# Self-attention stage: one order of operations for all engines, replaced by an order for each engine

**Profiler page.** The page is one execution under the profiler, slowest core; times in us unless marked ns, Lnnn a source line. Parts: engine busy times, 40 slices in busy tenths (PEclk is TensorE's granted clock), DMA queues, the critical chain, the costliest instruction groups (busy, mean ns, idle before and its releaser), DMA issues.

```text
span 1292.8 us, 18439 instructions
## 1 busy us (share of the span) xinstructions
PE 1131.1 (87%) x6378; PEld 679.5 (53%) x6378; DVE 749.5 (58%) x1301; ACT 675.6 (52%) x1448; POOL 456.4 (35%) x396
## 2 busy tenths in 40 slices
PE   3688888888888888899999985959999999897996
PEld 2555666665556666677666653623333433453454
DVE  3566666666666666446665633367866975665001
ACT  2466666666666666434444431326755756565221
POOL 3355565655555555422322216120110111223012
PEclk9899999999999999999999987958966977999998
DMA  4311111111111111200100000251303020220000
GB/s 118 65 33 34 34 33 33 34 33 33 34 33 34 33 33 34 58 1 1 42 1 2 2 1 0 66 135 25 82 9 74 1 45 19 57 56 1 1 16 17
DMA packets 34282, 44.02 MB, mean 34 GB/s; under 512 B 10287, under 2 KB 16751, under 8 KB 34192
## 3 DMA queue, kind: packets, MB, share of 16 engines
q1 hardware_dynamic: 33184, 39.33, 13.0%
q0 software_dynamic: 1008, 3.53, 0.9%
HBM read 18.40 MB, written 7.66 MB: 20 GB/s over the span
## 4 chain that ended last, share of the span: by engine, by line
PE 59%; issue 15%; DVE 11%; ACT 6%; POOL 4%; SPq 2%; DMA 1%; POOLq 0%; ACTq 0%; DVEq 0%
PE out_bank L798 9%; PE score_pair L780 7%; PE out_bank L969 6%; PE score_pair L1020 5%; PE pt_bank L787 5%; PE pt_bank L948 4%; DVE nmax L1337 3%; PE proj_bank L761 2%; PE score_pair L925 2%; PE proj_bank L767 2%; ACT arena L1179 2%; PE score_pair L827 2%; PE out_bank L844 2%; PE proj_bank L817 2%; DVE arena L1474 2%
## 5 line engine op out<-in xcount | busy, mean ns | idle before, releaser
L651 POOL TENSOR_TENSOR arena<-arena,rden 128x1024 f32<-128x1024 f32 x128 | 242.2, 1893 | 236.3 <-DVE rden L1341 236.3
L1179 ACT ACTIVATE arena<-score_pair,nmax 128x512 f32<-128x512 f32 x256 | 173.6, 683 | 175.6 <-DVE nmax L1337 174.9
L1337 DVE TENSOR_REDUCE nmax<-score_pair 128x2 f32<-128x1024 f32 x128 | 156.1, 1220 | 176.1 <-PE score_pair L780 176.0
L1404 DVE TENSOR_REDUCE nmax<-score_pair 128x2 f32<-128x1024 f32 (+1 forms) x160 | 179.4, 1136 | 69.1 <-PE score_pair L925 51.7
L787 PE MATMUL pt_bank<-ident,arena 128*128 128x128 f32 x1024 | 147.7, 277 | 40.8 <-DVE pt_sb L1344 40.8
L787 PEld LDWEIGHTS pt_bank<-ident,arena 128*128 128x128 f32 x1024 | 116.6, 141 | 109.9 <-issue 71.6
L780 PE MATMUL score_pair<-k_turn,split 128*128 128x512 f32 x512 | 150.8, 418 | 7.6 <-DMA k_turn<-split 7.6
L1252 ACT ACTIVATE arena<-pt_bank 128x512 f32<-128x512 f32 (+1 forms) x214 | 122.3, 596 | 65.5 <-PE pt_bank L948 27.1
L798 PE MATMUL out_bank<-pt_sb,v_sb 128*64 128x512 f32 x512 | 124.0, 603 | 13.9 <-ACT pt_sb L1183 13.9
L925 PE MATMUL score_pair<-k_turn,split 32*128 32x512 f32 x256 | 99.4, 553 | 14.8 <-issue 8.8
L780 PEld LDWEIGHTS score_pair<-k_turn,split 128*128 128x128 f32 x512 | 95.4, 197 | 26.2 <-issue 8.5
(11 more groups left out here) (221 smaller groups left out, 1970.9 us busy)
## 6 DMA issues: line engine op xcount, KB each, us to landing
k_turn<-split SPq DMA_DIRECT2D x128, 128.0 KB, 2.4
split<-rows_q SPq DMA_DIRECT2D x96, 64.0 KB
rows_q<-dense SPq DMA_DIRECT2D x16, 256.0 KB, 2.0
k_turn<-rows_k SPq DMA_DIRECT2D x48, 64.0 KB
rows_k<-dense SPq DMA_DIRECT2D x8, 256.0 KB, 3.3
x<-in_x SPq DMA_DIRECT2D x4, 256.0 KB, 3.5
wo_sb<-in_L_xattn_wo POOLq DMA_DIRECT2D x2, 512.0 KB, 5.2
arena<-in_L_xattn_w POOLq DMA_DIRECT2D x1, 1024.0 KB, 6.6
```

Of the source, the lines that this page charges most:

```text
L651: nc.gpsimd.tensor_tensor(pair, pair, bcast(inverse, [P, 2, S]), ALU.mult).then_inc(deep_probs, 1)
L1179: nc.scalar.activation(probs_deep[:, a, n, :], score_bank[n % 4], ACT.Exp, bias=nmax[:, a, n:n + 1], accum_out=den[:, a, n:n + 1]).then_in ...
L1337: nc.vector.reduce_max(nmax[:, a, n - 1:n + 1], score_pair[n // 2 % 2][:, :, :], AX.X, negate=True).then_inc(deep_max, 1)
L1404: nc.vector.reduce_max(dst, src, AX.X, negate=True).then_inc(top_ready, 1)
```

**Timings so far.**

- median of 3 runs: 1288.66 us
- the profiled execution's own time: 1294.67 us
- its span in the profile: 1292.8 us
- mean granted TensorE clock: 0.934
- PE busy: 1131.1 us (87%)
- DVE busy: 749.5 us (58%)
- ACT busy: 675.6 us (52%)
- POOL busy: 456.4 us (35%)

**Reference program.**

```python
h = _layernorm(x, g1, b1)
x = _attention(h, h, wq1, wk1, wv1, wo1, bo1) + x
# _attention, per batch and head:
q = (x @ wq).reshape(B, Sq, N_HEADS, D_HEAD)
k = (cond @ wk).reshape(B, Sk, N_HEADS, D_HEAD)
v = (cond @ wv).reshape(B, Sk, N_HEADS, D_HEAD)
scale = D_HEAD ** (-0.5)
attn = jnp.einsum('bqhd,bkhd->bhqk', q, k) * scale
attn = jax.nn.softmax(attn, axis=-1)
out = jnp.einsum('bhqk,bkhd->bqhd', attn, v).reshape(B, Sq, N_HEADS * D_HEAD)
return out @ wo + bo
```

**Change tried.** The one list is replaced by four, DEEP_PE, DEEP_ACT, DEEP_DVE and DEEP_POOL, each walked by its own engine. What each operation computes, and the tiles it reads and writes, stay as they were; only the order in which an engine comes to it differs, and with it how far the steps overlap. Two waits follow the new orders: the projections, which share one bank, wait for the reader of whatever projection came before them in TensorE's order, and the exponential waits for another count of turned blocks. The output projection is woven behind the last step's transposes, and the last norms are placed per engine.

```diff
@@ -163,30 +163,32 @@
     27: "O8", 28: "O9", 29: "O10", 30: "O11", 31: "U2", 32: "N2", 33: "Y2"}
 
 
-DEEP_STEP = """S0@0 S1@0 T6@2 R3@1 T7@2 QP0@-1 QH0@-1 S2@0 S3@0 T0@1 PV1@2 QS0@-1 T1@1 KP0@-1 OC0@2 KH0@-1
-    S4@0 S5@0 R0@0 T2@1 KS0@-1 T3@1 T4@1 R1@0 WS0@-2 S6@0 S7@0 VP0@0 PV0@1 VC0@0 T5@1 R2@0"""
-DEEP_POST = "O0 O1 O2 O3 U0 O4 O5 N0 O6 Y0 O7 U1"
-
-
-def deep_order():
-
-    out = [("HS", 0, 0), ("WS", 0, 0), ("WS", 1, 0), ("QP", 0, 0), ("QH", 0, 0), ("QS", 0, 0), ("KP", 0, 0), ("KH", 0, 0), ("KS", 0, 0)]
-    posts = order_of(DEEP_POST)
-    for s in range(WIDE_STEPS + 2):
-        for kind, n, lag in tokens(DEEP_STEP):
-            if 0 <= s - lag < WIDE_STEPS:
-                out.append((kind, s - lag, n))
-                if s >= WIDE_STEPS and kind in ("T", "PV") and posts:
-                    part, m = posts.pop(0)
-                    out.append((part, 1, m))
-        if s in (4, 12, 20):
+DEEP_PE = """T3@2 T4@2 S6@1 S7@1 VP0@1 T5@2 S0@0 T6@2 S1@0 QP0@-1 PV0@2 T7@2 S2@0 T0@1 S3@0 S4@0 S5@0 KP0@-1 T1@1 T2@1
+    PV1@2"""
+DEEP_ACT = """QH0@-1 S0@0 S1@0 T7@2 KH0@-1 T1@1 S2@0 S3@0 S4@0 T3@1 OC0@2 S5@0 VC0@0 T5@1 S6@0 S7@0"""
+DEEP_DVE = """R1@1 S7@1 R2@1 T6@2 S1@0 R3@1 QS0@-1 T0@1 S3@0 S5@0 T2@1 R0@0 KS0@-1 T4@1"""
+DEEP_POOL = """WS0@-1 R1@1 R2@1 R3@1 R0@0"""
+DEEP_LAST_POSTS = {"pe": "Y0", "act": "Y0", "dve": "N0 U1", "pool": "U0 U1"}
+
+
+def deep_program(engine, order):
+
+    out = [("WS", 0, 0), ("HS", 0, 0)] if engine == "pool" else [("HS", 0, 0)] if engine == "act" else []
+    posts = [("O", 1, n) for n in range(8)] if engine == "pe" else []
+    for s in range(-3, WIDE_STEPS + 3):
+        if (engine == "act" and s in (2, 10, 18)) or (engine == "pool" and s in (3, 11, 19)):
             out.append(("HS", s // 8 + 1, 0))
-        if s in (8, 10, 12, 14):
+        for kind, n, lag in tokens(order):
+            if not 0 <= s - lag < WIDE_STEPS or (kind, s - lag) == ("WS", 0):
+                continue
+            if engine == "dve" and (kind, s - lag, n) == ("T", WIDE_STEPS - 1, 6):
+                out.append(("U", 1, 0))
+            out.append((kind, s - lag, n))
+            if posts and kind in ("T", "PV") and s - lag == WIDE_STEPS - 1 and (kind, n) not in (("T", 0), ("T", 1)):
+                out.append(posts.pop(0))
+        if engine == "pool" and s in (8, 10, 12, 14):
             out.append(("BI", 1, (s - 8) // 2))
-    return out + [(part, 1, m) for part, m in posts]
-
-
-DEEP = deep_order()
+    return out + posts + [(kind, 1, n) for kind, n in order_of(DEEP_LAST_POSTS[engine])]
 
 
 def wide_order():
...
@@ -741,6 +743,15 @@
             return score_bank[3] if k in (1, 2) else score_bank[2 + b % 2]
 
 
+        shared = [(kind, i) for kind, i, n in deep_program("pe", DEEP_PE) if kind in ("QP", "KP", "VP")]
+
+        def shared_read(pe, kind, i):
+
+            at = shared.index((kind, i))
+            if at:
+                before, j = shared[at - 1]
+                pe.wait_ge({"QP": q_deep_low, "KP": k_deep_low, "VP": v_deep_ready}[before], j + 1)
+
         def chunk_of(n):
             return n // 4 * 2 + n % 2, n // 2 % 2
...
@@ -751,18 +762,18 @@
             if kind == "QP":
                 pe.wait_ge(w_deep_split, 2 * (i + 1))
                 pe.wait_ge(h_deep_split, b + 1)
-                wait(pe, v_deep_ready, i - 1)
+                shared_read(pe, kind, i)
                 for m, (mw, mh) in enumerate(((0, 0), (0, 1), (1, 0))):
                     last = nc.tensor.matmul(proj_bank[:, :], w_parts[:, a, mw, 0, :], h_parts[b % 2][:, mh, :], start=m == 0, stop=m == 2)
                 last.then_inc(q_deep_full, 1)
             if kind == "KP":
-                pe.wait_ge(q_deep_low, i + 1)
+                shared_read(pe, kind, i)
                 for m, (mw, mh) in enumerate(((0, 0), (0, 1), (1, 0))):
                     last = nc.tensor.matmul(proj_bank[:, :], w_parts[:, a, mw, 1, :], h_parts[b % 2][:, mh, :], start=m == 0, stop=m == 2)
                 last.then_inc(k_deep_full, 1)
             if kind == "VP":
                 pe.wait_ge(hT_ready, trn(0) + b + 1)
-                pe.wait_ge(k_deep_low, min(i + 2, WIDE_STEPS))
+                shared_read(pe, kind, i)
                 for c in range(QT):
                     last = nc.tensor.matmul(proj_bank[:, c * P:(c + 1) * P], hT[:, b, c * P:(c + 1) * P], deep_w[2][:, cols_of],
                                             start=True, stop=True)
...
@@ -1175,7 +1186,7 @@
             if kind == "S":
 
                 act.wait_ge(deep_max, 4 * i + n // 2 + 1)
-                wait(act, deep_turned, 8 * (i - 2) + 7 + n // 4)
+                wait(act, deep_turned, 8 * (i - 2) + (6 if n < QT else 8))
                 nc.scalar.activation(probs_deep[:, a, n, :], score_bank[n % 4], ACT.Exp, bias=nmax[:, a, n:n + 1],
                                      accum_out=den[:, a, n:n + 1]).then_inc(deep_exp, 1)
             if kind == "T" and n % 2:
...
@@ -1521,8 +1532,8 @@
             dve.wait_ge(ctx_tr, 1)
             dve.wait_ge(ctx_zeroed, 1)
             nc.vector.tensor_copy(ctxT[:, :, 0:SC], pt_bank[0][0:DC, :].rearrange("p (b s) -> p b s", s=P)[:, :, 0:SC]).then_inc(ctx_ready, 1)
-            for kind, i, n in DEEP:
-                if (kind, i, n) == ("S", 4, 0):
+            for kind, i, n in deep_program("dve", DEEP_DVE):
+                if (kind, i, n) == ("S", 4, 1):
                     dve_constants(dve)
                 dve_deep(dve, kind, i, n)
             for kind, i, n in WIDE:
```

More of the change, by code:

```diff
@@ L704, in gpsimd_program @@
                 pool_norm(pool, 0, part, n)
-            for kind, i, n in DEEP:
+            for kind, i, n in deep_program("pool", DEEP_POOL):
                 pool_deep(pool, kind, i, n)
@@ L1072, in tensor_program @@
             last.then_inc(ctx_tr, 1)
-            for kind, i, n in DEEP:
+            for kind, i, n in deep_program("pe", DEEP_PE):
                 pe_deep(pe, kind, i, n)
@@ L1290, in scalar_program @@
                 act_turn(act, 0, b)
-            for kind, i, n in DEEP:
+            for kind, i, n in deep_program("act", DEEP_ACT):
                 act_deep(act, kind, i, n)
```

**Forecast.** TensorE was taken to bound the middle of the stage. 30 steps x 1.77 us = 53 us won, less about 5 and about 6 us, net 42 us: 1289 - 42 = 1247 us, range 1226 to 1272 us.

**After the run.** The edit saved 6.2% of the run time.

| | before | after |
|---|---|---|
| median | 1287.01 us (4 runs, 1275.15 to 1296.33) | 1214.08 us (4 runs, 1194.92 to 1229.92) |
| ratio, 95% interval | | 0.938 [0.918, 0.958] |
| profiled execution, its time and its span | 1294.67 us, 1292.8 us | 1229.92 us, 1228.0 us |
| mean granted TensorE clock in it | 0.934 | 0.928 |
| PE / DVE / ACT / POOL busy | 1131.1 / 749.5 / 675.6 / 456.4 us | 1116.8 / 753.0 / 675.4 / 455.0 us |

The account below looks back on a forecast made before the run.

Parts of the forecast that it names:

- TensorE bounds the stage, and the waits vanish: Middle of the stage: TensorE, busy 14.0 us of a 15.78 us step, is the bound; its 1.77 us of waits nearly vanish.
- A step falls by the 1.77 us of idle time: Steady steps of the stage: each loses TensorE's 1.77 us of idle time; 30 steps give 53 us.
- the sum: Whole kernel: 53 us won over 30 steady steps, about 5 and about 6 us given back, net 42 us.
- 5 us given back, since TensorE changes between scores and transposes more often: TensorE in each step: one more change between scores and transposes, costing about 5 us in all.
- 6 us given back for filling and draining the deeper overlap: Ends of the stage: filling and draining a deeper overlap, with the last norms standing later, costs about 6 us.
- The first steps' extra idle time stays: First steps, 25 to 160 us: TensorE's 25.6 us idle, against 15 us at the steady rate; the extra is expected to stay.
- the 42 us forecast: Whole kernel: the predicted net gain, 1289 - 42 = 1247 us.
- The rival, a lower clock for a denser TensorE: TensorE's clock: at 0.88 a step takes 15.9 us, kernel near 1300 us; given little weight (0.05 for any slower outcome).

**Why the prediction was right about the mechanism and wrong about the size.**

The main cause of the measured outcome: in the kernel before, TensorE had 13.53 us of work in a step of 15.78 us, and the one order made it stop for VectorE and ScalarE in every step. It lost the rest at two waits, one of 1.32 us before transpose T4 (VectorE ran a 1.23 us maximum ahead of the copy that empties the transpose bank) and one of 0.42 us before a product with the values (for ScalarE's copy); behind the first stood a loop of TensorE and VectorE that would have kept the step at 15.7 us without it. In the changed kernel TensorE waits nowhere in the middle of the stage (279.85 us busy of 280). The stage, with about 32 steps, ended 69.4 us earlier, and the profiled span fell by 64.8 us.

**TensorE bounds the stage, and the waits vanish: right.** The prediction walked the four new orders through one step with the durations of the trace and found every operand ready in time. The chip showed it: no wait of TensorE from 160 to 440 us, the other engines at 10.5 (VectorE), 10.3 (ScalarE) and 8.8 us (GpSimd) of work in a step of 13.5 us.

**A step falls by the 1.77 us of idle time: the step of the sum that failed.** It fell by 2.25 us. The prediction took TensorE's busy time before, 14.0 us a step, as work that stays; 0.5 us of it went away with the waits. One wait put into the changed kernel (the copy of T0 behind two maxima on VectorE) showed the price directly: 1.07 us idle, and 1.25 us more for the step; busy rose from 13.53 to 13.73 us with the same instructions. Two waits a step at such a price give 0.4 us of the 0.5; where the last 0.1 us comes from was not tried. With T4 moved in the kernel before, which left three waits a step of 0.7, 0.4 and 0.4 us, busy was 253.33 x 15.74 / 280 = 14.24 us: there is less idle time than before and more busy time, and the step is as long. The Trainium skill bears on this: in "Perfetto Trace Analysis", section "Identifying the Most-Contended Engine", matmul busy share is called a poor measure of the room that is left, because matmuls are pipelined, and its section "Tensor Engine Instruction (MATMUL, LD_WEIGHTS)" says that their ends are estimated. The trace agrees: 89% busy before, where the work was 13.53 / 15.78 = 86%.

**5 us given back, since TensorE changes between scores and transposes more often: missed.** No reading stood behind this figure. Whatever such changes cost is within the 13.53 us, which are less than the 14.0 that were counted on.

**6 us given back for filling and draining the deeper overlap: missed.** This too was a guess. The first value projection came 3.2 us earlier, not later, and from the last one to the next stage it took as long as before, within 0.1 us.

**The first steps' extra idle time stays: right in the main.** From 25 to 160 us TensorE was idle for 25.6 us before, which is 11 us above the rate of the later steps, and for 14.0 us in the changed kernel, whose later steps have no idle time.

The three misses add up: the 31 steps between the first and the last value projection gave 66.1 us, where the sum had 53 less 5, and 3.3 us were won outside them, where it gave back 6. That is 18 + 9 = 27 us, all that lies between the 42 us forecast and the 69.4 us measured for the stage.

**The rival, a lower clock for a denser TensorE: did not occur in the stage.** At 99.9% busy the granted clock stayed at 1.00 there. The part behind the stage took 733.3 us instead of 728.7, at 0.88 instead of 0.89; this is small and of the size by which runs of one kernel differ.

**What the prediction didn't ask: whether the largest wait was the bound.** It was not. In the kernel before, moving T4 alone out of its wait's way left the time as it was (ratio 0.998 [0.992, 1.004]): the step was held at 15.74 us by a loop, 12.29 us mostly on TensorE from the value projection to the start of VectorE's maximum of score block S5, then 3.45 us on VectorE (maximum, copy, key remainder) up to the next value projection. In the changed kernel TensorE has 5.4 us of other work beside that chain, and the key remainder is ready 1.4 us before the value projection. Nor does the gain survive with one engine's new order missing: with VectorE or with TensorE put back to its old order in the changed kernel the stage ended at 602.3 and 604.2 us, later than the 564.1 us of the kernel before. TensorE's clock doesn't explain that: with VectorE's old order a step without a fall of the clock still took 16.22 us, against 15.78. For ScalarE this is not shown, as the order that was put in (the stage ended at 635.9 us) had two copies swapped that the kernel before had not, and for GpSimd it was not tried. Of small changes to the kernel before only T4's move was tried. One that gives VectorE another order, with its copy ahead of the maximum or the key remainder sooner, was not, so that no small set of moves would reach 13.53 us is not shown.

**What to carry to other kernels.**

When several engines share one order of operations, read the loop and not the single wait: the time from an operation to its own next turn, through every engine, is what a step can't go below, and a wait that is moved away comes back elsewhere on that loop. Each engine's order then has to be made for the others', with other work standing on the bound engine beside each chain that leaves it and comes back. And when a forecast takes away waits of TensorE, it should count more than their idle time, here 1.25 us for a wait that showed 1.07 us, and 2.25 us for 1.77 us a step.

**What the runs showed of the hardware that was not expected.**

With VectorE's old order, TensorE waited 2.4 us once in each step. Behind some of these waits, not all, its clock fell. Windows of that kernel (start and end, length; busy us of PE, PEld, DVE, ACT and POOL, each with its instructions; granted clock; DMA share; GB/s), a wait without a fall and then one with it:

```profile
210.00:212.00 2.00, 0.00 (x0) 0.00 (x0) 1.95 (x4) 0.00 (x0) 0.00 (x0) 1.00 0.00 0
212.00:214.00 2.00, 1.69 (x11) 1.42 (x11) 1.65 (x3) 0.68 (x2) 0.21 (x1) 1.00 0.00 0
...
226.00:230.00 4.00, 1.60 (x5) 0.97 (x4) 3.89 (x6) 0.00 (x0) 0.00 (x0) 0.85 0.00 0
230.00:232.00 2.00, 2.00 (x11) 1.63 (x11) 0.10 (x2) 1.46 (x3) 1.83 (x1) 0.50 0.00 0
```

After 2.41 us of idle time the key projection ran at 1.00 (2.4 GHz) and took 0.97 us; after 2.40 us in the next step it ran at 0.50 (1.2 GHz) and took 1.56 us, eight transposes took 1.91 us instead of 1.04, and the step 17.94 instead of 16.22 us. With waits of 1.07 us (the late copy of T0), and of 2.0 and 1.1 us (TensorE's old order), the mean clock from 160 to 440 us was 1.00 and 0.99.
